# Kronecker expert products placed crosswise on TensorE, GELU in place, and head norms kept once per head

**Profiler page.** One profiled execution on the slowest core, in us unless ns is written; L12 is line 12 of the kernel. 1 busy time (PEld: TensorE's weight loads), 2 busy tenths in 40 slices (PEclk: granted clock), 3 DMA queues, 4 the chain that ended last, 5 costly groups with the idle time before them and its releaser, 6 DMA issues. The chain is left out here.

```text
span 2547.5 us, 50628 instructions
## 1 busy us (share of the span) xinstructions
PE 2346.8 (92%) x21302; PEld 1416.0 (56%) x21302; DVE 1812.2 (71%) x2930; ACT 1360.0 (53%) x2242; POOL 333.9 (13%) x191
## 2 busy tenths in 40 slices
PE   7999999999999897899999999879979789888886
PEld 4522222222222374477777777756544678878785
DVE  2888888888886175698899998944979355544545
ACT  4477777777777564555545555542323253424343
POOL 4300000000000014000000000002024533332420
PEclk9999999999999999999999999989989899999998
DMA  6462242322400111000000000010012422222220
GB/s 183 133 85 29 26 51 26 41 36 27 51 1 1 33 50 34 1 1 1 1 1 1 1 1 1 1 39 1 0 72 88 136 92 56 99 66 81 94 86 19
DMA packets 84953, 111.03 MB, mean 44 GB/s; under 512 B 19059, under 2 KB 67830, under 8 KB 82166
## 3 DMA queue, kind: packets, MB, share of 16 engines
q1 hardware_dynamic: 84726, 107.79, 18.0%
HBM read 82.19 MB, written 25.17 MB: 42 GB/s over the span
## 5 line engine op out<-in xcount | busy, mean ns | idle before, releaser
L420 DVE TENSOR_REDUCE top<-scores 128x1 f32<-128x1024 f32 x512 | 602.7, 1218 | 108.5 <-PE scores L256 108.5
L403 ACT ACTIVATE XT<-front 128x512 f32<-128x512 f32 x1024 | 552.7, 599 | 153.1 <-PE front L267 140.5
L267 PE MATMUL front<-qs,ks 99*128 99x512 bf16 x1024 | 347.8, 384 | 8.9 <-ACT XT L403 4.6
L256 PE MATMUL scores<-ks,qs 96*128 96x512 bf16 x1024 | 342.8, 382 | 5.0 <-DVE top L420 4.9
L267 PEld LDWEIGHTS front<-qs,ks 99*128 99x128 bf16 x1024 | 97.7, 97 | 325.0 <-ACT XT L403 237.8
L1090 DVE SCALAR_TENSOR_TENSOR both<-both,picks,expd 128x1024 f32<-128x1024 f32 x128 | 162.1, 1278 | 0.0
L1010 ACT ACTIVATE act_t<-pw_e 128x1024 f32<-128x1024 f32 x32 | 32.8, 1026 | 234.6 <-PE pw_e L920 234.6
L256 PEld LDWEIGHTS scores<-ks,qs 96*128 96x128 bf16 x1024 | 100.4, 98 | 101.0 <-DVE top L420 12.7
L1083 DVE TENSOR_TENSOR both<-sim 128x1024 f32<-128x1024 f32 x128 | 150.6, 1219 | 0.0
L981 ACT ACTIVATE expd<-both,shift 128x1024 f32<-128x1024 f32 x128 | 138.1, 1140 | 4.3 <-DVE both L1083 3.8
L898 PE MATMUL pg<-XT,spare 128*128 128x512 f32 x256 | 123.7, 606 | 8.5 <-DVE early L1029 8.5
(11 more groups left out here) (319 smaller groups left out, 3985.5 us busy)
## 6 DMA issues: line engine op xcount, KB each, us to landing
qs<-q_parts SPq DMA_DIRECT2D x96, 128.0 KB, 6.3
ks<-k_parts SPq DMA_DIRECT2D x96, 128.0 KB, 6.9
expert_slot<-in_b_up SPq DMA_DIRECT2D x4, 2048.0 KB, 8.2
expert_slot<-in_a_up SPq DMA_DIRECT2D x4, 2048.0 KB, 10.1
expert_slot<-in_route_down SPq DMA_DIRECT2D x4, 2048.0 KB, 11.0
hot_d<-kept_xt SPq DMA_DIRECT2D x112, 64.0 KB, 2.0
q_parts<-spare SPq DMA_DIRECT2D x16, 384.0 KB, 3.0
k_parts<-spare SPq DMA_DIRECT2D x16, 384.0 KB, 3.0
```

The lines of the kernel that those rows point to most:

```text
L256: mm = pe.matmul(scores[:, slot, half * CH:(half + 1) * CH], qs[0:STACK, u % SLOTS, h, q * P:(q + 1) * P], ks[0:STACK, u % SLOTS, h, half ...
L267: pe.matmul(scores_t[:, n % BANKS, :], ks[0:ROWS, u % SLOTS, h, kb * P:(kb + 1) * P], qs[0:ROWS, u % SLOTS, h, qh * CH:(qh + 1) * CH], sta ...
L403: act.activation(probs[:, t % DEPTH, h, :], scores_t[:, n % BANKS, :], ACT.Exp, scale=float(HD) ** -0.5).then_inc(probs_ready, 1)
L420: dve.tensor_reduce(top[:, n % TOPS:n % TOPS + 1], scores[:, slot, :], AX.X, ALU.max).then_inc(job_read, 1)
```

**Timings so far.**

| | before |
|---|---|
| median of 3 runs | 2554.72 us (2547.43 to 2560.21) |
| the profiled execution: its own time / its span | 2549.33 us / 2547.5 us |
| TensorE busy / VectorE / ScalarE / GpSimd | 92% / 71% / 53% / 13% |
| granted TensorE clock, mean | 0.97 |
| first expert gather to the end, from the trace | about 2000 to 2547.5 us |
| DMA, mean share of 16 engines on the main queue | 18.0% |

**Task.**

```python
def _L1_attn_ref(x, w_qkv, w_out, b_out, norm_g, norm_b):
    ...
    dots = jnp.einsum('bhid,bhjd->bhij', q, k)
    norm = jnp.sqrt(jnp.sum(dots * dots, axis=-1, keepdims=True))
    attn = dots / jnp.maximum(norm, EPS) * norm_g + norm_b
    out = jnp.einsum('bhij,bhjd->bhid', attn, v)
    out = jnp.transpose(out, (0, 2, 1, 3)).reshape(b, n, dim)
    return jnp.einsum('bnm,om->bno', out, w_out) + b_out

def kmoe(x_flat, W_router, A, B, scale, bias, d_in1, d_in2, d_out1, d_out2, top_k):
    logits = x_flat @ W_router.T
    vals, idx = jax.lax.top_k(logits, top_k)
    probs = jax.nn.softmax(vals, axis=-1)
    xs = x_flat.reshape(-1, d_in1, d_in2)
    Ag = A[idx]
    Bg = B[idx]
    Y = jnp.einsum('nkoi,nij,nkpj->nkop', Ag, xs, Bg)
    out = jnp.einsum('nkop,nk->nop', Y, probs).reshape(-1, d_out1 * d_out2)
    return out * scale + bias
...
x_flat = x.reshape(-1, D1 * D2)
h = kmoe(x_flat, W_up, A_up, B_up, scale_up, bias_up, D1, D2, F1, F2, TOP_K)
h = jax.nn.gelu(h, approximate=False)
y = kmoe(h, W_down, A_down, B_down, scale_down, bias_down, F1, F2, D1, D2, TOP_K)
```

**Patch.** In the attention, the norm is summed and inverted once per head and spread again over the head's 16 features by a matmul; the product with the values is folded into the output weights, once per batch entry (merge).

```diff
-                    pe.wait_ge(fold_kept, B)
-                pe.matmul(pn[:, :], mask[:, :], prod[:, n % DEPTH, :], start=True, stop=True).then_inc(n_ready, 1)
...
-            def against_values(n):
...
+                for g in range(P // ROWS):
+                    mm = pe.matmul(pn[g * ROWS:(g + 1) * ROWS, 0:P], per_head[:, :], prod[:, n % DEPTH, g * P:(g + 1) * P],
+                                   start=True, stop=True)
+                mm.then_inc(n_ready, 1)
+
+            def spread(n):
+                pe.wait_ge(inv_ready, n + 1)
...
+                for g in range(P // ROWS):
+                    mm = pe.matmul(pm[:, n % DEPTH, g * P:(g + 1) * P], to_head[:, g, :], inv[:, n % DEPTH, :],
+                                   start=True, stop=True)
+                mm.then_inc(spread_ready, 1)
+
+            def merge(b):
...
+                for k in range(DT):
+                    mm = pe.matmul((pa, pn)[b % 2][:, k * D:(k + 1) * D], gm[:, b, 1, k, :], wos[:, k, :], start=True, stop=True)
+                mm.then_inc(merge_ready, 1)
...
-                        mm = pe.matmul(py[:, j % DEPTH, t, :], scaled[:, (c * DT + k) % KEPT, col:col + P], wos[:, k, :],
+                        mm = pe.matmul(py[:, j % DEPTH, t, :], scaled[:, (c * DT + k) % KEPT, col:col + P], merged[:, c * CH // S, k, :],
...
+                    dve.wait_ge(spread_ready, n - DEPTH + 1)
+                dve.tensor_scalar(inv[:, n % DEPTH, :], norm[:, n % DEPTH, :], FLOOR, None, ALU.max).then_inc(floored, 1)
+                dve.wait_ge(floored, n + 1)
+                dve.reciprocal(inv[:, n % DEPTH, :], inv[:, n % DEPTH, :]).then_inc(inv_ready, 1)
...
-                dve.scalar_tensor_tensor(scaled[:, n % KEPT, :], inv[:, n % DEPTH, :], CEIL, pm[:, n % DEPTH, :],
-                                         ALU.min, ALU.mult).then_inc(scaled_ready, 1)
+                dve.tensor_tensor(scaled[:, n % KEPT, :], pm[:, n % DEPTH, :], qt[:, n % QTS, :], ALU.mult).then_inc(scaled_ready, 1)
```

```diff
-    def twice(w):
-
-        count, rows, cols = w.shape
-        full = np.zeros((2, count, rows, 2, cols), w.dtype)
-        for half in range(2):
-            full[half, :, :, half, :] = w
-        return full.reshape(P, 2 * rows * cols // 64, 64)
+    def by_turns(w):
+
+        return w.reshape(E, 8, 2, 4, 32).transpose(2, 0, 1, 3, 4).reshape(P, 32, 32)
```

```diff
             def gather_up(c, phase):
-                if c:
-                    pe.wait_ge(slot_landed[phase], 16 * (2 + phase) * c)
-                    if phase == 0:
-                        pe.wait_ge(y_kept, c * GROUPS // 4)
...
-                for i in range(JOBS):
...
+                for i in range(0, JOBS, 2):
                     g = gather_number(c, phase, i)
                     ring_free(g, phase)
+                    ring_free(g + 1, phase)
+                    if g == RING - 2:
+                        pe.wait_ge(ohu_ready, 2)
                     for f in range(PER_BANK):
                         for r2 in range(2):
-                            mm = pe.matmul(ring[r2 * W2:(r2 + 1) * W2, g % RING, f * P:(f + 1) * P],
-                                           slots[phase][:, i * PER_BANK + f, :], ohu[:, r2, phase, :],
-                                           start=True, stop=True)
-                    mm.then_inc(gathered, 1)
+                            for k in range(K2):
+                                for u in range(2):
+                                    half, to = slice(u * E, (u + 1) * E), (r2 * K2 + k) * W1
+                                    mm = pe.matmul(ring[to:to + W1, (g + u) % RING, f * P:(f + 1) * P],
+                                                   up_tables[phase][half, i // 2 * PER_BANK + f, :],
+                                                   ohu[half, phase, r2, k, :], start=True, stop=True)
+                                    if f == PER_BANK - 1 and r2 and k:
+                                        mm.then_inc(gathered, 1)
```

```diff
                 pe.wait_ge(kept_dve, (c * GATHERS + 2 * JOBS) // 2)
-                for g in range(GROUPS):
-                    if g >= BUFS:
-                        pe.wait_ge((mid_act, mid_dve)[(g - BUFS) % 2], (c * GROUPS + g - BUFS) // 2 + 1)
+                if c:
+                    pe.wait_ge(z_added, c * 4)
+
+                def first_products(d):
+                    if d >= 2:
+                        pe.wait_ge(mid_act, c * DOUBLES + d - 1)
+                        pe.wait_ge(mid_dve, c * DOUBLES + d - 1)
                     for i in range(G):
-                        pair = g * G + i
-                        for r2 in range(2):
-                            half = slice(r2 * W2, (r2 + 1) * W2)
-                            mm = pe.matmul(ring[half, g % BUFS, i * W2:(i + 1) * W2], xb[half, pair, :],
-                                           g1[half, pair, :], start=True, stop=True)
-                    mm.then_inc(s1_ready, 1)
-                for g in range(GROUPS):
...
-                    if g >= BUFS:
-                        pe.wait_ge(biased, n - BUFS + 1)
+                        for o in range(2):
+                            g = 2 * d + o
+                            pair = g * G + i
+                            for r2 in range(2):
+                                half, to = slice(r2 * W2, (r2 + 1) * W2), (r2 + o) % 2 * W2
+                                mm = pe.matmul(first_bank(g)[to:to + W2, i * W2:(i + 1) * W2], xb[half, pair, :],
+                                               g1[half, pair, :], start=True, stop=True)
+                            if i == G - 1:
+                                mm.then_inc(s1_ready, 1)
+
+                def second_products(d):
+                    pe.wait_ge(mid_act, c * DOUBLES + d + 1)
+                    pe.wait_ge(mid_dve, c * DOUBLES + d + 1)
+                    if d >= 2:
+                        pe.wait_ge(biased, c * GROUPS + 2 * (d - 1))
                     for i in range(G):
-                        pair = g * G + i
-                        for r2 in range(2):
-                            half = slice(r2 * W2, (r2 + 1) * W2)
-                            mm = pe.matmul(ring[half, BUFS + g % BUFS, i * W2:(i + 1) * W2],
-                                           g2[half, pair, :], mid[half, pair, :], start=True, stop=True)
-                    mm.then_inc(s2_ready, 1)
+                        for o in range(2):
+                            g = 2 * d + o
+                            pair = g * G + i
+                            for r2 in range(2):
+                                at = (r2 + o) % 2 * W2
+                                mm = pe.matmul(second_bank(g)[r2 * W2:(r2 + 1) * W2, i * W2:(i + 1) * W2],
+                                               g2[at:at + W2, pair, :], mid[at:at + W2, pair, :], start=True, stop=True)
+                            if i == G - 1:
+                                mm.then_inc(s2_ready, 1)
+
+                first_products(0)
+                first_products(1)
+                for d in range(DOUBLES):
+                    second_products(d)
+                    if d + 2 < DOUBLES:
+                        first_products(d + 2)
 
...
-                                           ht[half, f + cross, :], start=(f == 0), stop=(f == W2 - 2))
+                                           h[half, :, f + cross], start=(f == 0), stop=(f == W2 - 2))
```

```diff
-                for g in range(GROUPS + LAG):
-                    if g < GROUPS:
-                        n = c * GROUPS + g
-                        if n >= BUFS:
-                            pe.wait_ge(t_act, n - BUFS + 1)
-                            pe.wait_ge(t_dve, n - BUFS + 1)
+                for d in range(DOUBLES + 1):
+                    if d < DOUBLES:
+                        n = c * GROUPS + 2 * d
+                        if n >= ROOMS:
+                            pe.wait_ge(t_act, n - 2)
+                            pe.wait_ge(t_dve, n - 2)
                         for i in range(G):
-                            pair = (i % T.CLASSES) * W1 + g * 2 + i // T.CLASSES
-                            for r2 in range(2):
-                                half = slice(r2 * W2, (r2 + 1) * W2)
-                                mm = pe.matmul(ring[half, g % BUFS, i * W2:(i + 1) * W2], h[half, pair, :],
-                                               g3[half, pair, :], start=True, stop=True)
-                        mm.then_inc(t_ready, 1)
-                    if g >= LAG:
-                        g_ = g - LAG
-                        n = c * GROUPS + g_
-                        pe.wait_ge(t_act, n + 1)
-                        pe.wait_ge(t_dve, n + 1)
-                        bank = (c * GROUPS + g_) // 4
-                        if bank >= 2 and g_ % 4 == 0:
-                            pe.wait_ge(y_kept, bank - 1)
-                        for i in range(2):
-                            for k in range(K2):
-                                for cl in range(T.CLASSES):
```

(144 more changed lines are left out.)

202 lines of the change are left out of this document (118 added, 84 removed).

**Effect.** Change in run time: +0.71%.

| | before | after |
|---|---|---|
| median of 6 runs each | 2552.84 us (2547.43 to 2560.21) | 2570.73 us (2566.17 to 2576.36) |
| ratio after / before | | 1.0071, 95% interval 1.005 to 1.0092 |
| span of the profiled execution | 2547.5 us | 2574.6 us |
| TensorE busy | 2346.8 us (92%) | 2271.9 us (88%) |
| matmul records | 21302 | 23606 |

The unchanged stages ahead of the attention ended 5.7 us later in the profiled execution of after, and the filter between attention and experts kept its length (101.4 and 101.5 us). The attention gained 14.3 us and the experts lost 35.6 us. TensorE was busy for 75 us less and yet the kernel got longer: the loss lies in its idle time and in the one group whose busy time grew, the routing.

The account below looks back on a forecast made before the run. TensorE was taken to bound both changed stages, at a rate set by how many array parts work at once. Savings of 64 + 36 + 10 + 7 less 28 us gave 89 us less: 2465 us, range 2420 to 2515.

Parts of the forecast that it names:

- The gain of about 100 us: Experts: 64 us saved in the first, second and T products plus 36 us saved in the gathers of up.
- 6144 crosswise records at 22 ns: Experts' first, second and T products, placed crosswise on the array: 135 us instead of 199, saving 64 us.
- 4096 gather records at 20 ns: Experts' gathers of up: 82 us instead of 118, saving 36 us, despite twice as many records.
- The gathers' doubled count: Experts' gathers of up: records double to 4096, each using an eighth of the array, yet 36 us are saved.
- The strided read: Routing of down in the experts: strided moving operand priced at twice the routing's 28 ns, adding 28 us.
- The waits around routing: Experts: interleaving and in-place GELU cut ScalarE's time ahead of routing and first products, saving about 10 us in all.
- The attention: Attention loop, set by TensorE: norm records fall from 17.2 us to about 5, merging costs a few; about 7 us saved.
- The rival that the prediction named as strongest: Experts: weight loads set the pace, products and gathers gain nothing, stride adds 87 us; near 2590 us; slower given 0.05.

**Why the prediction was wrong.**

The forecast was 2465 us (2420 to 2515), 89 us faster; the kernel took 2570.73 us, 0.7% slower than before. Two causes make up the outcome. The loss is the routing's strided read of its moving operand: its matmuls took 74.6 us instead of 32.1, and with the same bytes read contiguously 34.7 us and the whole kernel 2531.7 us, 0.6% faster than before. The gain of about 100 us that was to outweigh it did not come, because in this stage of many small matmuls TensorE gets its instructions in blocks of 256 that start 3.9 us apart in the median and never closer than 3.26 us. Where the matmuls are shortest that is about 29 ns for each matmul record, a pace at which the kernel before already ran in its second products (60.9 us for 2048 records, 30 ns).

**The step that failed: paces of short bursts were taken as lasting ones.** The prediction priced 6144 crosswise records at 22 ns and 4096 gather records at 20 ns, between a burst of 74 records at 18 ns and the routing's 28 ns. As busy time this came out almost to the microsecond: 136.3 us against 135 for the first, second and T products, 81.0 against 82 for the gathers. That close a match is partly luck, as 22 and 20 ns were picked between rows and the bursts measured run at 17 ns. As elapsed time it was wrong, and instruction waits were no term of the sum. Idle time ahead of those groups rose by 58.2 and 43.3 us, so that busy and idle together went from 214.4 to 209.8 us for the products and from 127.6 to 133.8 us for the gathers. Undoing the crosswise placing alone, with as many instructions, left the kernel at 2567.84 us: the first and second products were then busy for 137.3 us instead of 93.6 and idle for 7.3 instead of 51.5. Issuing the gathers as half as many matmuls of twice the width, with as many streamed columns, brought it to 2529.72 us. Halving the streamed columns of the gathers and products, and the weight columns of the products, left it at 2571.27 us; its granted clock fell to 0.70 to 0.74 in the changed chunks, from 0.87 to 0.93, but where it stood at 1.00 the halved T products were no faster either (3.56 and 4.13 us for a block, against 3.89).

The waits come every 128 records, 256 instructions, and fall inside groups where no semaphore is waited for. That they are waits for instruction blocks is read from this rhythm, from the packets of 16.4 KB in the page's instruction queue, and from their times: each of the 51 periodic waits in the expert stage of the kernel after ended 1.19 to 1.62 us after such a packet had been moved.

The Trainium skill, "Runtime: NRT & Kernel Launch", section "Instruction fetch mechanics", says that each engine's instructions are refilled in blocks of 16 KiB, 256 instructions, and that the cost of crossing a block is "mostly hidden". The size agrees with this trace. "Mostly hidden" agrees with the old gathers, where a record took 57.7 ns and 3.1 us were spent in issue waits, but not with the expert stage of after, where they are 125.0 us; there the measurement decides.

**The gathers' doubled count was a cost of its own.** It was taken as harmless since a record uses an eighth of the array. The old gathers (2048 records at 57.7 ns) were slow enough for instructions to keep up; the new ones (4096 records) need 32 blocks of 256, by estimate 125 us at the median of 3.9 us a block, close to the 133.8 us they took.

**The strided read was named, and priced too low.** The step was "twice the routing's 28 ns", 28 us; measured it is 74.6 - 32.1 = 42.5 us, a pace of 73 ns a record where contiguous rows had 31 to 34. It was put at too little, and not as a danger by itself; but with the gain gone even 28 us would have left nothing. The Trainium skill, "SBUF — State Buffer", in its section on the DMA port swizzle, states a penalty for each access that goes to a new 16-byte line. Each number read here, 256 bytes from the last, is on a new line, and the runs agree with a penalty: 74.6 us against 34.7 us, 2.15 times as long.

**The waits around routing.** Interleaving and GELU in place were to take away about 10 us. ScalarE's GELU did get faster (1109 to 627 ns mean), but TensorE's wait for the last one is still there: 8.9 us in four chunks, after 7.8. The last two groups of second products now end together, so that VectorE adds the bias of both (1.40 us in chunk 2) ahead of the last GELU, where it added that of one (0.75 us). The wait ahead of the first products grew instead of shrinking, from 11.7 to 35.9 us, 31.8 of them issue.

**The attention.** About 7 us were forecast and 14.3 us came (203.2 to 188.9 us). The norm matmuls fell from 17.2 to 6.8 us busy, close to the 5 assumed, and folding in the values took 4.2 us. Spreading the norm took 17.3 us and 2.7 us of waits, where the product with the values had taken 16.3. What was left out were the waits for VectorE: 6.1 us ahead of the norms and 6.7 us ahead of the outputs in before, 0.8 and 0.0 us in after, with the reciprocal at 15.2 us instead of 53.5.

**The sum.** Gathers +6.2, products -4.6, y +0.8, routing +42.5 and its wait +1.1, attention -14.3 come to +31.7 us; the profiled spans differ by 27.1 us, of which 5.7 us arose in unchanged stages. The rest, about -10 us, is spread over small groups and the overlap of interleaved ones, and was not traced further.

The rival that the prediction named as strongest had the right sign and half of the mechanism: crosswise products and gathers that gain nothing, and a costly stride. It blamed the weight loads, but these were themselves idle for 42.0 us ahead of the first products, waiting for nothing that the profile shows, and halved loads made the T products no faster. Its price for the stride, 87 us, was about twice the 42.5 us measured. Its 2590 us is also not the sum of its parts: 87 us more, with 15 us saved at 30 ns in the products and the 17 us of waits and attention kept, come to about 2610 us.

**What to carry to other kernels.**

Before a dense stretch of small matmuls is made faster on the array, divide its elapsed time by the number of records: at about 29 ns a record in float32 (256 instructions in 3.7 us) the engine was at the pace of its instruction supply here, and of the three things tried on these matmuls (less work in each, another placing, fewer and larger ones) only fewer and larger ones helped. A faster burst in the timeline is no proof of a pace; look for idle time marked "issue" that returns at a constant count of records. And when a copy into a contiguous layout is removed, price the reader's stride on TensorE first: here the copy on GpSimd was off the path (no wait of TensorE in the expert stage of before ended with it) and the strided read that replaced it was on it.

**What the runs showed of the hardware.**

- TensorE's instruction blocks (256 instructions, 16.4 KB) started no closer than 3.26 us in after and 3.36 us in before. Moving a block took only 0.88 to 1.47 us in the expert stage of after, so the bytes do not fill the period; the rest is the 1.04 us or more before a packet starts and the 1.19 to 1.62 us after it has ended. Why these take that long was not tried.
- In the bursts of first products, 64 records with 64x64 tiles on all four quarters of the array ran in 1.1 us, 17 ns each; on the two diagonal quarters first, second and T products needed 206.0 / 6144 = 34 ns of busy time.
- Routing with a moving operand at a stride of 64 float32 numbers: 473 ns mean and 73 ns pace a record, against 302 ns and 34 ns contiguous, with equal tiles and counts.
- The granted clock was lower in the runs where TensorE was idle more or did less in each matmul: a mean of 0.970 before and 0.956 after, and 0.926 with the halved matmuls. From 2177 to 2192 us it was 1.00 (2.4 GHz) in after and 0.50 (1.2 GHz) with the halved matmuls, and the instruction blocks came at the same pace: 3.5 to 3.8 us in after, 3.5 to 3.7 us with the halved ones.
